# Mixture-of-adapters stage: where in its slots the adapter product, the remainder, the statistics and the last addition stand

**Trace summary.** How to read it: one execution, slowest core, us unless ns; L and a number is a source line. 1 busy time by engine, 2 the same in 40 slices (tenths; PEclk the granted TensorE clock), 3 DMA queues, 4 the chain that set the end, 5 groups by cost and what they waited for, 6 DMA issues and landing times.

```text
span 800.6 us, 9709 instructions
## 1 busy us (share of the span) xinstructions
PE 748.7 (94%) x3570; PEld 517.3 (65%) x3570; DVE 449.2 (56%) x1016; ACT 361.1 (45%) x606; POOL 266.2 (33%) x210
## 2 busy tenths in 40 slices
PE   7999998999999999999874999999999999999894
PEld 4568887888888888788653455555555454445772
DVE  5768765321112345324554898778887887153654
ACT  3645565333433423333301355555566657784112
POOL 2756547544466763444101201112102003020224
PEclk9999999999999999999997899999999999999998
DMA  8820001622323223202998010001000000000011
GB/s 332 345 115 5 1 1 39 220 103 79 96 101 118 79 88 110 80 0 33 131 126 142 0 42 3 1 2 51 3 1 1 3 0 14 1 1 1 1 40 66
DMA packets 16118, 51.58 MB, mean 64 GB/s; under 512 B 2563, under 2 KB 3459, under 8 KB 14662
## 3 DMA queue, kind: packets, MB, share of 16 engines
q1 hardware_dynamic: 14278, 47.80, 19.6%
q10 hardware_dynamic: 1792, 3.15, 3.1%
HBM read 41.11 MB, written 2.10 MB: 54 GB/s over the span
## 4 chain that ended last, share of the span: by engine, by line
PE 78%; DVE 8%; DMA 4%; POOL 4%; ACT 2%; issue 2%; SPq 1%; ACTq 0%; POOLq 0%; DVEq 0%
PE psum L1317 9%; PE psum L1318 9%; PE psum L1319 9%; PE psum L1561 8%; PE psum L1573 8%; PE psum L1476 8%; PE psum L1348 6%; PE psum L1350 6%; PE psum L1349 6%; PE psum L1322 4%; DVE psum L782 2%; POOL wo_raw L1203 2%; PE psum L1564 2%; DMA qt<-ql 2%; DVE rowmax L786 2%
## 5 line engine op out<-in xcount | busy, mean ns | idle before, releaser
L1142 ACT ACTIVATE probs<-psum 128x512 f32<-128x512 f32 x288 | 161.2, 603 | 109.0 <-PE psum L1561 60.1
L1161 POOL TENSOR_TENSOR rstd<-ve,mhalf 128x1 f32<-128x1 f32 x64 | 37.4, 585 | 339.6 <-DVE ve L608 331.2
L1476 PE MATMUL psum<-kt,qt 112*128 112x512 f32 (+3 forms) x384 | 131.4, 400 | 8.5 <-DMA qt<-ql 3.5
L786 DVE TENSOR_REDUCE rowmax<-psum 128x1 f32<-128x512 f32 (+2 forms) x176 | 113.6, 685 | 23.8 <-PE psum L1479 11.9
L1561 PE MATMUL psum<-qt,kt 112*128 112x512 f32 x288 | 120.7, 441 | 6.7 <-DMA qt<-shift_t 6.2
L1196 POOL TENSOR_TENSOR wf_lo<-wf_raw,wf_hi 128x1536 fp32r<-128x1536 f32 x28 | 98.1, 3504 | 74.4 <-ACT wf_hi L919 74.3
L1561 PEld LDWEIGHTS psum<-qt,kt 112*128 112x128 f32 x288 | 53.6, 190 | 67.7 <-ACT probs L1142 49.1
L1476 PEld LDWEIGHTS psum<-kt,qt 112*128 112x128 f32 x384 | 70.6, 195 | 35.2 <-DVE rowmax L782 13.2
L782 DVE CUSTOM_DVE_ANT_0 psum<-psum,late 128x512 f32<-128x512 f32 (+1 forms) x128 | 77.5, 648 | 25.7 <-PE psum L1476 25.0
L680 DVE TENSOR_TENSOR hid<-silu,psum 128x512 f32<-128x512 f32 x28 | 19.2, 687 | 127.3 <-PE psum L1350 116.3
L1348 PE MATMUL psum<-mt_hi,wf_hi 128*128 128x512 f32 x224 | 87.7, 391 | 0.3 <-PE psum L1319 0.3
(11 more groups left out here) (157 smaller groups left out, 1303.8 us busy)
## 6 DMA issues: line engine op xcount, KB each, us to landing
wf_raw<-in_wf SPq DMA_DIRECT2D x28, 768.0 KB, 4.3
wo_raw<-in_wo SPq DMA_DIRECT2D x9, 1024.0 KB, 11.7
x<-in_x SPq DMA_DIRECT2D x8, 256.0 KB, 10.6
wq_raw<-in_wq SPq DMA_DIRECT2D x8, 256.0 KB, 5.3
out<-x SPq DMA_DIRECT2D x8, 256.0 KB, 2.0
we_raw<-in_we SPq DMA_DIRECT2D x4, 382.0 KB, 3.6
wkv_raw<-in_wkv SPq DMA_DIRECT2D x1, 1280.0 KB, 5.4
rows<-in_c_rows SPq DMA_DIRECT2D x1, 1024.0 KB, 6.7
```

The costliest lines, as they stand in the source:

```text
L786: dve.tensor_reduce(rowmax[:, b, part, q, j:j + nh], s1_bank(use)[:, 0:nh * kw].rearrange("p (h k) -> p h k", h=nh), X, ALU.max)\
L1142: act.activation(probs[:, use % P_BUFS, :], s2_bank(use), ACT.Exp).then_inc(p_ready, 1)
L1476: ins = pe.matmul(dst[:, i * kw:(i + 1) * kw], qt[0:STK, j + i, cols(t)], kt[:, q, k0:k0 + kw], start=(i == 0), stop=not diagonal, skip_gr ...
```

**Starting point.**

- time, median of 3: 802.67 us (802.13 to 803.67)
- profiled execution, its time and span: 802.38 us, 800.6 us
- busy: TensorE / VectorE / ScalarE / GpSimd: 748.7 / 449.2 / 361.1 / 266.2 us
- mean granted TensorE clock: 0.979
- the chain that ended last: TensorE 78%, VectorE 8%, DMA 4%, GpSimd 4%

**Reference program.**

```python
base = xf @ base_W.T
logits = xf @ gate_W.T
top_vals, top_idx = jax.lax.top_k(logits, TOP_K)          # TOP_K = 2 of 28
top_probs = jax.nn.softmax(top_vals / TEMP, axis=-1)
gate_full = jnp.zeros((N, N_EXPERTS)).at[jnp.arange(N)[:, None], top_idx].add(top_probs)
h = jnp.einsum('nd,erd->ner', xf, lora_A)                 # rank 8
h = h * (gate_full * SCALING)[:, :, None]
lora_out = jnp.einsum('ner,eor->no', h, lora_B)
out = base + lora_out
...
x = x + _layernorm(_L1_ffn_ref(_layernorm(x, axis=-1), ...), axis=-1)
```

**Change tried.** For tile `t`, the turn of `hs` moves from odd slot `2t+3` to even slot `2t+2`, between logits and base product of tile `t+1`; the adapter product moves from slot `2t+5` to `2t+3`. The split of the turned values moves along, the remainder (`h_low`) to between the two halves of `gates`. Statistics and power move from slot `2t+7` to `2t+3`, scaling and addition to slot `2t+5`. The addition of tile 7 is made by VectorE and not by GpSimd, and two slots fall away at the end.

```diff
@@ -166,7 +166,7 @@
 
     slots = [[t, kb, p, None, None, None] for t in range(NT) for p in range(2) for kb in range(t + 1)]
     scores = len(slots)
-    for e in range(2 * (NT + 3)):
+    for e in range(2 * (NT + 2)):
         slots.append([None, None, None, None, None, e])
     for slot in slots:
         slot[3] = [[] for g in range(4)]
@@ -868,6 +868,8 @@
                 dve.tensor_tensor(prob[:, t, 0:1], top[:, t, 1:2], top[:, t, 0:1], ALU.subtract).then_inc(gap_ready, 1)
                 link(dve.max_index(topi[:, t, :], top[:, t, :], l))
                 link(dve.tensor_copy(top[:, t, 0:2], topi[:, t, 0:2]))
+
+            def gates_on(t):
                 dve.wait_ge(gap_exp, t + 1)
                 pr = prob[:, t, :]
 
@@ -895,11 +897,18 @@
                 if e % 2 == 0:
                     if i < NT:
                         gates(i)
-                else:
-                    if 3 <= i:
-                        post_stats(3, i - 3, O3[(i - 3) % 4])
                     if 1 <= i <= NT:
                         h_low(i - 1)
+                    if i < NT:
+                        gates_on(i)
+                else:
+                    if 1 <= i <= NT:
+                        post_stats(3, i - 1, O3[(i - 1) % 4])
+                    if i == NT + 1:
+                        dve.wait_ge(x_ready[3], NT - 1)
+                        dve.wait_ge(delta_ready[3], NT)
+                        dve.tensor_tensor(x[:, NT - 1, :], x[:, NT - 1, :], delta_of(3, NT - 1), ALU.add)\
+                           .then_inc(x_ready[3], 1)
 
             for t, kb, p, after, steps_back, e in slots:
                 for g in range(4):
@@ -1116,18 +1125,17 @@
             def experts(e):
                 i = e // 2
                 if e % 2 == 0:
-                    if i < NT:
-                        act.wait_ge(gap_ready, i + 1)
-                        act.activation(prob[:, i, 1:2], prob[:, i, 0:1], ACT.Exp).then_inc(gap_exp, 1)
-                else:
                     if 1 <= i <= NT:
                         t = i - 1
                         act.wait_ge(ht_done, t + 1)
                         if t >= 2:
                             act.wait_ge(y_done[3], t - 1)
                         split_hi(ht_hi[:, t % 2], HT[0:ER // 2, :].rearrange("p (c n) -> p c n", c=2), ht_hi_ready)
-                    if 3 <= i:
-                        post_apply(3, i - 3, O3[(i - 3) % 4])
+                    if i < NT:
+                        act.wait_ge(gap_ready, i + 1)
+                        act.activation(prob[:, i, 1:2], prob[:, i, 0:1], ACT.Exp).then_inc(gap_exp, 1)
+                elif 2 <= i:
+                    post_apply(3, i - 2, O3[(i - 2) % 4])
 
             batch = 0
             for t, kb, p, after, steps_back, e in slots:
@@ -1305,9 +1313,12 @@
                             pre_scale(3, u)
                             if u == 6:
                                 adapter_weights(1)
-                if e is not None and e % 2 and e // 2 >= 3:
-                    post_scale(3, e // 2 - 3)
-                    add(3, e // 2 - 3)
+                if e is not None and e % 2:
+                    i = e // 2
+                    if 2 <= i <= NT:
+                        add(3, i - 2)
+                    if 1 <= i <= NT:
+                        post_scale(3, i - 1)
 
 
         @block.tensor
@@ -1608,24 +1619,33 @@
                     pre_turn(3, t)
 
             def experts(e):
-                i = e // 2
-                if e % 2 == 0 and i < NT:
-                    pe.wait_ge(nt_ready[3], i + 1)
-                    hi, lo = tile_transpose(3, i)
-                    if i == 0:
-                        pe.wait_ge(we_ready, KC)
-                    if i >= 2:
-                        pe.wait_ge(hs_ready, i - 1)
-                    for k in range(KC):
-                        ins = product(L3[i % 2], hi[:, k], lo[:, k], we_hi[:, k, HID:], we_lo[:, k, HID:],
-                                      k == 0, k == KC - 1)
-                    ins.then_inc(l3_done, 1)
-                    if i >= 4:
-                        pe.wait_ge(delta_ready[3], i - 3)
-                    for k in range(KC):
-                        product(O3[i % 4], hi[:, k], lo[:, k], we_hi[:, k, 0:HID], we_lo[:, k, 0:HID], k == 0, False)
-                if e % 2 and 2 <= i < NT + 2:
-                    t = i - 2
+                i, t = e // 2, e // 2 - 1
+                if e % 2 == 0:
+                    if i < NT:
+                        pe.wait_ge(nt_ready[3], i + 1)
+                        hi, lo = tile_transpose(3, i)
+                        if i == 0:
+                            pe.wait_ge(we_ready, KC)
+                        if i >= 2:
+                            pe.wait_ge(hs_ready, i - 1)
+                        for k in range(KC):
+                            ins = product(L3[i % 2], hi[:, k], lo[:, k], we_hi[:, k, HID:], we_lo[:, k, HID:],
+                                          k == 0, k == KC - 1)
+                        ins.then_inc(l3_done, 1)
+                    if 0 <= t < NT:
+                        pe.wait_ge(hs_ready, t + 1)
+                        if t:
+                            pe.wait_ge(ht_ready, t)
+                        for c in range(2):
+                            ins = turn(HT[0:ER // 2, c * P:(c + 1) * P],
+                                       hs[:, t % 2, c * (ER // 2):(c + 1) * (ER // 2)])
+                        ins.then_inc(ht_done, 1)
+                    if i < NT:
+                        if i >= 4:
+                            pe.wait_ge(delta_ready[3], i - 3)
+                        for k in range(KC):
+                            product(O3[i % 4], hi[:, k], lo[:, k], we_hi[:, k, 0:HID], we_lo[:, k, 0:HID], k == 0, False)
+                elif 0 <= t < NT:
                     pe.wait_ge(ht_ready, t + 1)
                     if t == 0:
                         pe.wait_ge(lb_ready, 2)
@@ -1633,14 +1653,6 @@
                         ins = product(O3[t % 4], ht_hi[:, t % 2, c], ht_lo[:, t % 2, c], lb_hi[:, c], lb_lo[:, c],
                                       False, c == 1)
                     ins.then_inc(y_done[3], 1)
-                if e % 2 and 1 <= i <= NT:
-                    t = i - 1
-                    pe.wait_ge(hs_ready, t + 1)
-                    if t:
-                        pe.wait_ge(ht_ready, t)
-                    for c in range(2):
-                        ins = turn(HT[0:ER // 2, c * P:(c + 1) * P], hs[:, t % 2, c * (ER // 2):(c + 1) * (ER // 2)])
-                    ins.then_inc(ht_done, 1)
 
             pe.wait_ge(k_ready, 2)
             pe.wait_ge(v_ready, 2)
```

**Outcome.** Faster: a run takes 1.5% less time than it did.

The changed kernel takes 791.41 us (median of four runs, 791.25 to 792.15) against 803.09 us on the same chip: ratio 0.985, 95% interval 0.983 to 0.987, about 11.7 us less. The forecast was 792.4 us, about 10.2 us less.

What follows compares the result with a forecast made beforehand. TensorE was taken to set the last stage's pace, about 5.8 us per tile; gains of 3.7 + 1.2 + 1.7 + 0.6 + 2.4 + 0.6 = 10.2 us gave 792.4 us, range 790.0 to 796.0.

Steps and rivals of the forecast that it cites:

- waits for a free accumulator: Last stage, base product on TensorE: waits for an earlier tile's scaled result, 3.7 us, vanish with statistics and read-out one tile earlier.
- a hole ahead of the attention's last projection: TensorE's 1.2 us wait for the projection's low part, to be filled by the first adapter product, about 1.4 us of work.
- a stretch at a low clock: TensorE's 5.2 us at mean clock 0.67 behind a longest wait: 1.7 us comes back if idle time brought it about.
- a wait at the end: Two adapter products wait for the low part of the turned gates; later only the last tile's does, 0.6 us gained.
- GpSimd's queue: At the end GpSimd works through four tiles, starting the last tile's power 2.4 us late; earlier statistics remove that.
- the last addition: Last tile's addition, 1.26 us on GpSimd, costs an estimated 0.6 us on VectorE: 0.6 us gained.
- The other side, VectorE's chain: Gates, remainder and statistics form one VectorE chain per tile; gated values 1.5 us late would lose 12 us, about 804.5 us.

**Why the prediction was right.**

The time came out 1 us below the forecast of 792.4 us, within its range of 790 to 796 us. The forecast added six gains to 10.2 us: waits for a free accumulator, a hole ahead of the attention's last projection, a stretch at a low clock, a wait at the end, GpSimd's queue and the last addition. Five came as forecast; for the low clock the size holds, but its cause is not shown.

**The main cause is the earlier read-out of each tile's result from its accumulator.** Moved alone, in an otherwise unchanged kernel, it took the time from 803.2 to 796.4 us (ratio 0.9907) and the last stage (from the turn of the last attention outputs to the end) from 65.5 to 57.6 us, 7.9 of the 11.1 us that the whole change takes from the stage. The earlier adapter product alone, with the read-out as late as before, gave 803.2 us (ratio 1.0003); on top of the early read-out it, with the last addition on VectorE, takes the other 3.2 us. With the read-out alone the waits for a free accumulator (3.7 us), the slow stretch behind them and GpSimd's queue at the end (2.4 us) are gone. One profiled execution of each kernel:

| kernel | last stage, us | TensorE's waits in it, us | last matmul's start to end, us |
|---|---|---|---|
| before | 65.5 | 6.8 | 9.5 |
| read-out alone earlier | 57.6 | 3.8 | 7.1 |
| product alone earlier | 64.2 | 5.6 | 11.1 |
| both (the change) | 54.4 | 1.3 | 6.6 |
| the change, the low part of the turned gates made behind the next tile's gates | 65.1 | 8.6 | 6.6 |
| the change, one idle time of 1.74 us put back | 56.4 | 3.0 | 6.6 |

Point by point:

- *Waits for a free accumulator, 3.7 us.* Right. They vanish with the early read-out and stand at 3.9 us in the run that has only the early product.
- *The product in the hole ahead of the projection, 1.2 us.* Right. The wait is still there with the read-out alone and gone with the early product. Both halves of the change were needed: the product alone makes TensorE finish earlier, and GpSimd's queue at the end, 3.9 us by then, takes most of it back.
- *One wait fewer at the end, 0.6 us.* Right: two waits of 0.93 and 0.94 us became one of 1.3 us.
- *GpSimd's queue and the last addition, 2.4 + 0.6 us.* Right: from the last matmul's start to the end it is 9.5 us before and 6.6 us after, 2.9 us less. The run with the read-out alone, where GpSimd still makes the last addition, has 7.1 us, so 0.5 us of it belong to the move to VectorE.
- *The slow stretch, 1.7 us.* The size nearly holds: before, matmuls of 512 columns started every 0.43 us there and every 0.23 us elsewhere. Ten starts there took 3.88 us (759.89 to 763.77) instead of about 2.33, so 1.55 us, and in the kernel after none in the stage is slow. The condition that the prediction set, that the idle time of 1.84 us ahead of it was the cause, isn't shown. An idle time of 1.74 us put back at the same place left the granted clock at 1.00 and cost only 2.0 us. A wait of 1.62 us there, with the earlier product alone, left it at 1.00 too. Such a gap does not bring the low level every time; what decides it stays open, and in that the term was partly luck.
- *The mis-sized term is the cost of a wait.* The sizes above, with 2.9 us at the end and 1.55 us for the slow stretch, add to about 10.0 us, and the stage lost 11.1. A wait costs more than the idle time in its row: at tile 4's wait, the longest before, the next matmul should have started at 757.56, 0.12 us behind the one ahead of it, and started at 759.55, 1.99 us later for a row of 1.84; the one after it came 0.34 us later instead of 0.23. That is about 0.25 us for each wait. The idle time put back bears it out: 1.74 us in its row, 2.0 us on the stage. Five of six waits went, an estimated 1.25 us, which with the 10.0 comes to 11.2 us. The timeline before:

```profile
757.44 0.28 PE L1319 MATMUL psum<-we_hi,qt 128*128 128x252 f32 x1
759.55 0.49 PE L1317 MATMUL psum<-we_hi,qt 128*128 128x512 f32 x1 [1.84 <-ACT delta L937]
759.89 0.58 PE L1318 MATMUL psum<-we_lo,qt 128*128 128x512 f32 x1
...
763.77 0.39 PE L1319 MATMUL psum<-we_hi,qt 128*128 128x512 f32 x1
```

- *The other side, VectorE's chain.* The prediction named a late VectorE as the way to lose, about 804.5 us if the gated values came 1.5 us late in every tile, and expected roughly 1 us of slack per tile to hold. It held, in the order chosen: after, VectorE is busy for 13.66 of 16.80 us (763.00 to 779.80), which leaves about 1.1 us free in a tile of 5.8 us. With the remainder (the low part of the turned gates) behind the next tile's gates and not between their halves, TensorE waited 8.6 us in seven waits and the kernel took 803.7 us (ratio 0.9994). This operation of 0.42 us, 2.8 us later behind its turn (4.0 us instead of 1.2 in tiles 4 to 6), costs the whole gain. Late gated values themselves were not tried.

**What to carry to other kernels.**

Where products go round a few accumulators, look at when a finished tile is read out, not only at the engine that fills them: here one tile less of lag removed the waits for a free accumulator and the queue behind the stage. Moving the producer earlier without its consumers left the time as it was, with a longer queue at the end. When a step is moved ahead, check that the small operation it needs is moved within its own engine's order as well.

**What the runs showed of the hardware.**

A wait of about 2 us does not always cost TensorE its clock, and in these traces the length of the wait does not decide it. Behind an idle time of 1.84 us (kernel before) the granted clock fell from the 2.4 to the 1.2 GHz level within half a microsecond of the restart. It fell about a microsecond behind the restart after 2.54 us (the low part of the turned gates made late: 3.6 us at a mean of 0.52) and after 1.70 us (the earlier product alone, ahead of the last product). It stayed at 1.00 behind 1.74 us (the idle time put back) and behind 1.62 us (the earlier product alone, tile 4).

GpSimd's additions hold up some of VectorE's small operations. In the timeline after:

```profile
765.74 1.29 POOL L1193 TENSOR_TENSOR x<-x,delta 128x512 f32<-128x512 f32 x1 [0.90 <-ACT delta L946]
765.87 0.21 DVE L879 TENSOR_SCALAR prob<-prob 128x1 f32<-128x1 f32 x1
766.12 0.95 DVE L880 TENSOR_SCALAR gate<-iota,top,prob 128x28 f32<-128x28 f32 x1
767.11 0.30 DVE L881 TENSOR_SCALAR gate<-iota,top,prob 128x28 f32<-128x28 f32 x1
```

L880 and L881 do the same work; the one that began during the addition took 0.95 us instead of 0.30 and ended at 767.07, 0.04 us behind the addition (765.74 + 1.29 = 767.03). In all four tiles of the stage in which L880 began during an addition it took 0.75 to 1.13 us and ended 0.04 to 0.05 us behind it. The operation on one column ahead of it took its usual 0.21 us. The Trainium skill, "SBUF — State Buffer", section "SBUF: two separate sides", says that VectorE, in some of its modes or with two inputs from SBUF, and GpSimd share a pair of ports that one of them holds for a whole instruction while the other blocks. This trace agrees for L880; in which mode it runs, no run here shows.
